# Three attention layers of a decoder as one flow of four heads a step

### Which function is being tuned?

```python
# layer 0: 16 heads of 16, 4 key/value heads, window mask (here the same as causal but for keys 128 or more back)
# layer 1: 8 heads of 32, keys and values from ctx_768 (8, 256, 192)
# layer 6: 16 heads of 16
q, k, v = h @ Wq + bq, src @ Wk + bk, src @ Wv + bv
scores = einsum('bhqd,bhkd->bhqk', q, k) / sqrt(dh)
att = softmax(where(mask, -1e9, scores))
out = einsum('bhqk,bhkd->bhqd', att, v) @ Wo + bo
```

### What was edited?

Layers 0, 1 and 6 leave `attention` for a new function `fours`. A step does four heads, one in each group of 32 partitions, with scores of head r in PSUM bank r; the transposes of heads 0 and 2 go to bank 4, of 1 and 3 to bank 5, the values product of all four to bank 6, and projections (q, k, v, out, transposed input: "items") one by one to bank 7. The slots of the items between the steps are laid out ahead. There are 32 steps for a 16-wide layer and 16 for the 32-wide one. The masked layer takes the maximum over the columns that the mask leaves, the order of heads in the packed weights is the natural one, and the two masks' full-size tiles move into the work tile.

```diff
         self.CS = self.per // 2
         self.wide = dh == 16 and not normed
         self.parts = 2 if dh == 16 else 1
-        self.order = [2 * g + j for j in range(2) for g in range(4)] if dh == 16 else list(range(self.per))
+        fours = dh == 16 and not normed and not selected
+        self.order = [2 * g + j for j in range(2) for g in range(4)] if dh == 16 and not fours else list(range(self.per))
         self.rows = max(dh, 32)
         self.G = heads // 2
...
-        self.triangle = sb("triangle", [P, 3 * P], BF16)
+        self.mask = {m: W[:, n * S:(n + 1) * S].bitcast(BF16).rearrange("p (q n) -> p q n", q=2)
+                     for n, m in enumerate(("causal", "window"))}
+        self.triangle = {m: sb(f"triangle_{m}", [P, 3 * P], BF16) for m in ("causal", "window")}
         self.before = sb("before", [P, 2, S])
         self.iota = sb("iota", [P, P])
         self.first8 = sb("first8", [P, NE, NE])
...
+class Fours:
+    def __init__(self, L):
+        self.NSU = L.H // 4
+        self.parts = L.parts
+        self.GT = B * self.NSU
+        self.items = []
+        self.at = {}
+        for u in range(-1, B):
+            plan = {}
+            if u < 0:
+                plan[-1] = [("hT", 0), ("hT", 1), ("k", 0), ("q", 0), ("v", 0)]
+            else:
+                for kind, v, slot in (("k", u + 1, 0), ("q", u + 1, 1 if self.NSU == 2 else 2),
+                                      ("v", u + 1, 2 if self.NSU == 2 else 4), ("o", u - 1, 2 * self.NSU - 1),
+                                      ("hT", u + 2, 2 * self.NSU - 1)):
+                    if 0 <= v < B:
+                        plan.setdefault(2 * u * self.NSU + slot, []).append((kind, v))
+            for slot in sorted(plan):
+                for kind, v in plan[slot]:
+                    self.at.setdefault(slot, []).append(len(self.items))
+                    self.items.append((kind, v, {"hT": "a", "k": "a", "q": "a", "v": "v", "o": "v"}[kind]))
+        self.first = len(self.at[-1])
+        self.last = len(self.items)
+        self.items.append(("o", B - 1, "v"))
...
+    def bank(self, n):
+        return n if n < self.first else 7
...
+    def pieces(self, u, i):
+        if u % 2 == 0:
+            return [x for x in range(5, 7) if (x - 5) * (self.NSU // 2) // 2 == i]
+        return [x for x in range(5) if x * self.NSU // 5 == i]
+def fours(k, layer):
+    nc, L = k.nc, ATTN[layer]
...
+    def ring(first, n):
+        return [k.W[:, first + b * n * S:first + (b + 1) * n * S].rearrange("p (c n) -> p c n", n=S) for b in range(2)]
+    QT = ring(0, 2 * parts)
+    KT = ring(2048, 2)
+    OT = ring(3072, 2)
+    V = [k.W[:, 4096 + b * 2048:4096 + b * 2048 + 2 * L.H * 32] for b in range(2)]
+    Pb = k.Pb[:].rearrange("p a b n -> p (a b n)").rearrange("p (r n) -> p r n", r=4)
+    PT = k.PT[:].rearrange("p a b n -> p (a b) n")
+    nm, sums, rs = (x[:].rearrange("p a b -> p (a b)").rearrange("p (s m) -> p s m", m=8) for x in (k.nm, k.sums, k.rs))
...
+    def head(g, r):
+        u, i = divmod(g, NSU)
+        c, j = divmod(i, parts)
+        return c, c * L.per + (2 * r + j if parts == 2 else r)
...
+    def tensor_item(pe, n):
+        kind, u, engine = F_.items[n]
+        out = k.ps[:, F_.bank(n), :]
+        a = u % 2
+        if n > F_.first:
+            engine = F_.items[n - 1][2]
+            pe.wait_ge(k.copied_v if engine == "v" else k.copied_a, F_.copied(n, engine))
...
+        @block.scalar
+        def _(act):
+            for n in F_.at[-1]:
+                scalar_item(act, n)
+            for g in range(GT + 1):
+                if g:
+                    act.wait_ge(k.pT_ready, 4 * g - 1)
+                    nc.scalar.activation(PT[:, 2, 0:used], k.ps[:, 4, 0:used], ACT.Copy).then_inc(k.pT_copied_a, 1)
+                ended = F_.ended(g)
+                if g == GT:
+                    values(act, ended)
+                if g < GT:
+                    for r in range(4):
+                        if r == 3 and ended:
+                            values(act, ended)
+                        act.wait_ge(k.negmax_ready, 4 * g + r + 1)
+                        if g:
+                            act.wait_ge(k.pT_ready, 4 * (g - 1) + r + 1)
+                        for qt in range(2):
+                            m = 2 * r + qt
+                            lo, hi = columns(qt)
+                            nc.scalar.activation(Pb[:, r, lo:hi], k.ps[:, r, lo:hi], ACT.Exp,
+                                                 bias=nm[:, g % 8, m:m + 1],
+                                                 accum_out=sums[:, g % 8, m:m + 1]).then_inc(k.probs_ready, 1)
+                    act.wait_ge(k.pT_ready, 4 * g + 2)
+                    nc.scalar.activation(PT[:, 1, 0:used], k.ps[:, 5, 0:used], ACT.Copy).then_inc(k.pT_copied_a, 1)
+                for half in range(2):
+                    for n in F_.slot(g, half):
+                        scalar_item(act, n)
+        @block.tensor
+        def _(pe):
+            def transpose_probs(g, r):
+                pe.wait_ge(k.probs_ready, 8 * g + 2 * r + 2)
+                if r >= 2 or g:
+                    pe.wait_ge(*{0: (k.pT_copied_a, 2 * g), 1: (k.pT_copied_v, 2 * g),
+                                 2: (k.pT_copied_v, 2 * g + 1), 3: (k.pT_copied_a, 2 * g + 1)}[r])
+                for n, (kt, qt) in enumerate(tiles):
+                    lo, hi = columns(qt)
+                    m = nc.tensor.transpose(k.ps[:, 4 + r % 2, n * P:(n + 1) * P],
+                                            Pb[:, r, lo + kt * P:lo + (kt + 1) * P], k.ident[:])
+                m.then_inc(k.pT_ready, 1)
+            for n in F_.at[-1]:
+                tensor_item(pe, n)
+            for g in range(GT + 1):
+                if g < GT:
+                    u, i = divmod(g, NSU)
+                    a = u % 2
+                    if i == 0:
+                        copies(pe, F_.ends("qk", u))
+                    if g:
+                        pe.wait_ge(k.probs_ready, 8 * g)
+                    if masked:
+                        for r in range(4):
+                            nc.tensor.matmul(k.ps[:, r, 0:used], k.identb[:], k.triangle[L.mask][:],
+                                             start=True, stop=False, skip_group_check=True)
+                    for qt in (1, 0):
+                        lo, hi = columns(qt)
+                        for r in range(4):
+                            rows = slice(32 * r, 32 * (r + 1))
+                            m = nc.tensor.matmul(k.ps[:, r, lo:hi], QT[a][rows, i, qt * P:(qt + 1) * P],
+                                                 KT[a][rows, i // parts, 0:hi - lo], start=not masked, stop=True,
+                                                 skip_group_check=masked)
+                            if qt == 0:
+                                m.then_inc(k.scores_ready, 1)
+                if g:
+                    for r in (2, 3):
+                        transpose_probs(g - 1, r)
+                for n in F_.slot(g, 0):
+                    tensor_item(pe, n)
+                if g:
+                    s = g - 1
+                    u, i = divmod(s, NSU)
+                    c, j = divmod(i, parts)
+                    chunk = u * L.NC + c
+                    if i == 0:
+                        copies(pe, F_.ends("v", u))
+                    if j == 0 and chunk:
+                        pe.wait_ge(k.av_normed, chunk)
+                    pe.wait_ge(k.pT_copied_v, 2 * s + 2)
+                    pe.wait_ge(k.pT_copied_a, 2 * s + 2)
+                    for kt in range(2):
+                        q0 = P * kt if masked else 0
+                        for r in range(4):
+                            h = head(s, r)[1]
+                            m = nc.tensor.matmul(k.ps[32 * r:32 * (r + 1), 6, q0:S],
+                                                 V[u % 2][:, (kt * L.H + h) * 32:(kt * L.H + h + 1) * 32],
+                                                 PT[:, r, kt * S:(kt + 1) * S - q0], start=kt == 0 and j == 0,
+                                                 stop=kt == 1 and j == parts - 1, skip_group_check=True)
+                    if j == parts - 1:
+                        pe.wait_ge(k.rexp_ready, 2 * (chunk + 1))
+                        for q in range(2):
+                            m = nc.tensor.transpose(k.ps[:, 6, S + q * P:S + (q + 1) * P], k.rexp[:, chunk % 2, q, :],
+                                                    k.ident[:])
+                        m.then_inc(k.av_ready, 1)
+                if g < GT:
+                    if g == 0:
+                        copies(pe, F_.ends("v", 0))
+                    for r in (0, 1):
+                        transpose_probs(g, r)
+                for n in F_.slot(g, 1):
+                    tensor_item(pe, n)
+            tensor_item(pe, F_.last)
...
+        @block.vector
+        def _(dve):
...
+            for n in F_.at[-1]:
+                vector_item(dve, n)
```

(263 more changed lines are left out.)

3 lines of the change are left out of this document (1 added, 2 removed).

### What did one profiled run look like?

How to read it: one execution, slowest core, us unless ns; L and a number is a source line. 1 busy time by engine, 2 the same in 40 slices (tenths; PEclk the granted TensorE clock), 3 DMA queues, 4 the chain that set the end, 5 groups by cost and what they waited for, 6 DMA issues and landing times. The chain is left out here.

```text
span 3710.4 us, 48639 instructions
## 1 busy us (share of the span) xinstructions
PE 3218.6 (87%) x17264; PEld 2082.5 (56%) x17292; DVE 1863.0 (50%) x4547; ACT 1417.8 (38%) x4738; POOL 215.5 (6%) x282
## 2 busy tenths in 40 slices
PE   7998876888899997879999999988999999962994
PEld 4555544444666664445556666664566666651662
DVE  5565575453555664436564556525555555652002
ACT  4554432332344542326564445400244444520110
POOL 1000001000000000000000000000000000013003
PEclk9999986886999996559999999998999999975997
DMA  1000001000000000010000000040000000041112
GB/s 49 0 0 17 9 17 47 0 0 0 22 3 5 3 1 15 0 47 1 0 0 32 3 5 3 7 198 0 25 1 1 1 2 14 5 181 48 57 57 79
DMA packets 22296, 88.56 MB, mean 24 GB/s; under 512 B 2479, under 2 KB 15502, under 8 KB 18689
## 3 DMA queue, kind: packets, MB, share of 16 engines
q1 hardware_dynamic: 19072, 79.04, 5.6%
q0 software_dynamic: 3072, 7.50, 0.7%
HBM read 72.74 MB, written 14.68 MB: 24 GB/s over the span
## 5 line engine op out<-in xcount | busy, mean ns | idle before, releaser
L794 ACT ACTIVATE Pb<-ps,nm 128x256 f32<-128x256 f32 (+1 forms) x768 | 326.3, 437 | 265.0 <-DVE nm L1067 183.0
L1361 ACT ACTIVATE Pb<-ps,nm 128x256 f32<-128x256 f32 (+1 forms) x896 | 397.2, 462 | 5.9 <-DVE nm L1447 4.7
L1067 DVE TENSOR_REDUCE nm<-ps 128x2 f32<-128x512 f32 (+1 forms) x448 | 236.3, 571 | 125.1 <-PE ps L883 123.5
L1353 ACT ACTIVATE PT<-ps 128x512 f32<-128x512 f32 (+1 forms) x224 | 126.9, 567 | 444.0 <-PE ps L1406 444.0
L1447 DVE TENSOR_REDUCE nm<-ps 128x2 f32<-128x512 f32 x320 | 205.9, 685 | 116.1 <-PE ps L1393 116.0
L1421 PE MATMUL ps<-PT,work 128*64 128x256 f32 (+1 forms) x1792 | 229.2, 376 | 37.2 <-DVE PT L1453 33.1
L900 PE MATMUL ps<-ident,Pb 128*128 128x128 f32 x1280 | 217.2, 299 | 37.1 <-ACT Pb L794 18.8
L1393 PE MATMUL ps<-work 64*128 64x256 f32 (+1 forms) x1792 | 240.6, 387 | 3.5 <-ACT Pb L1361 3.5
L1406 PE MATMUL ps<-ident,Pb 128*128 128x128 f32 x1664 | 230.7, 280 | 10.5 <-DVE Pb L1469 9.7
L1249 PE MATMUL ps<-hT,arena 128*128 128x256 f32 x896 | 220.2, 392 | 0.3 <-ACT hT L1291 0.2
L1406 PEld LDWEIGHTS ps<-ident,Pb 128*128 128x128 f32 x1664 | 178.0, 141 | 73.8 <-issue 33.5
(11 more groups left out here) (293 smaller groups left out, 4984.2 us busy)
## 6 DMA issues: line engine op xcount, KB each, us to landing
work<-moe SPq DMA_DIRECT2D x10, 2048.0 KB, 27.2
arena<-moe SPq DMA_DIRECT2D x6, 2048.0 KB, 13.7
arena<-w SPq DMA_DIRECT2D x2, 4224.0 KB, 12.9
cT<-ctxT SPq DMA_DIRECT2D x24, 192.0 KB, 2.9
arena<-w SPq DMA_DIRECT2D x1, 4096.0 KB, 12.1
xb<-work SPq DMA_DIRECT2D x2, 2048.0 KB, 9.1
Pb<-xb SPq DMA_DIRECT2D x8, 512.0 KB, 4.8
arena<-w SPq DMA_DIRECT2D x2, 1282.0 KB, 5.5
```

Of the source, the lines that this page charges most:

```text
L794: nc.scalar.activation(k.Pb[:, s % 2, m, 0:keys], k.ps[:, 2 * (s % 2) + j, q * S:q * S + keys], ACT.Exp, bias=k.nm[:, s, m:m + 1], accum_o ...
L1067: nc.vector.tensor_reduce(k.nm[:, s, 2 * j:2 * j + L.nt], src, AX.X, ALU.max, negate=True).then_inc(k.negmax_ready, 1)
L1361: nc.scalar.activation(probs(g, j, qt), k.ps[:, j, lo:hi], ACT.Exp, bias=k.nm[:, g % 16, m:m + 1], accum_out=k.sums[:, g % 16, m:m + 1]).t ...
```

### What were the times without the change?

| | us |
|---|---|
| median of 3 runs (3701.68 to 3711.76) | 3706.22 |
| the profiled execution, its own time | 3712.42 |
| span of its profile | 3710.4 |
| TensorE busy in it (87%) | 3218.6 |
| VectorE busy (50%) | 1863.0 |
| ScalarE busy (38%) | 1417.8 |

### What was expected?

The prediction took TensorE to bound layers 0, 1 and 6: 115 us from scores and values plus 55 us of idle, less 50 us of new waits, gave 120 us, so 3585 us, range 3525 to 3670 us.

### What happened to the run time?

Run time went down by 3.3%.

The changed kernel takes 3576.35 us (median of 4 runs, 3570.65 to 3600.09), the one before 3706.43 us (4 runs). The ratio is 0.9669, 95% interval 0.9629 to 0.9710. The two traced executions are 135.1 us apart, and the three layers that changed account for 119.9 us of that.

A forecast was written before the change was run, and what follows sets the result against it.

The forecast's parts named there:

- TensorE sets the pace: Layers 0, 1 and 6: TensorE bounds the old kernel, with some 3.1 us per two-head step in layer 6's steady part.
- part of the time of scores and values goes, 115 us: Layers 0, 1 and 6: four heads overlap as two do, saving 38, 26 and 51 us, 115 together.
- let the weight loads bound it: Four-head steps: weight loads may limit overlap, so scores were taken at 1.4 us and values at 1.2 us.
- 55 of 66 us of idle TensorE time go and 50 come back: Layers 0, 1, 6: projections moved between steps remove 55 us idle; new waits add 40 us of bubbles and 10 of queuing.
- items that queue on one bank: Projection items sharing one PSUM bank: their queuing was put at 10 us.
- one figure for every step: Each four-head step: some 4.5 us of transposes, values and projections against 3.8 us of exponentials, leaving a 0.5 us bubble.
- the next scores wait for all eight exponentials: Four-head steps: one set of score banks instead of two makes scores wait for exponentials, 3.8 us at 0.48 each.
- 115 + 55 - 50 = 120 us: Whole kernel: score and value savings plus removed idle, less added waits, give a 120 us gain.
- The way to the other side: Four groups overlap no better than two; single score banks cost 1.5 us a step, ending near 3770 us; slower: 0.07.

### Why was the prediction right?

The forecast was 3585 us, with a range of 3525 to 3670; measured were 3576 us, against 3706 before. The main cause of the gain is that four heads side by side take as little TensorE time as two. With scores and values put back to two heads at a time in the changed kernel, by issuing a full-height transpose between the pairs, the kernel took 3757 us, and the three changed layers went from 649.9 to 818.7 us. The forecast came so near by luck: two of its terms missed, in opposite directions and by the same amount.

- "TensorE sets the pace" was right for the kernel before: it was busy for 698.0 of 769.8 us in the three layers. Giving the changed kernel 172 us more of busy TensorE time, by the two heads at a time, cost 169 us.
- That part of the time of scores and values goes, 115 us, had the right mechanism, mis-sized. Their time is halved: scores from 164.4 to 87.0 us, values from 156.5 to 78.8, together 155 us. I had let the weight loads bound it, at 1.4 and 1.2 us for four heads; they don't. Four heads' scores take 1.15 us and their values 1.07 us, and the 16 weight loads of the scores take 0.74 us, as long as eight did before:

```profile
1794.13 0.74 PEld L1808 LDWEIGHTS ps<-work 32*128 32x128 f32 x16 [0.91 <-ACT Pb L1766]
```

- That 55 of 66 us of idle TensorE time go and 50 come back was wrong, and this is the step that failed. Idle time in the three layers rose from 71.8 to 115.6 us, by 44 us where the sum has a fall of 5. The changed kernel's TensorE waits in layers 0 to 6, the largest of the new code (total us, times, longest; L1802 are the mask's matmuls ahead of the scores in layer 0, L1808 the scores, L1833 the values, L1786 the transposed probabilities, L1606, L1616 and L1627 projections and transposed inputs, which share one PSUM bank):

```profile
PE ps L1833 <- DVE PT L1887: 27.7, 27, 1.5
PE ps L1802 <- ACT Pb L1766: 14.8, 24, 1.0
PE ps L1606 <- DVE X L1662: 12.8, 15, 0.9
PE ps L1616 <- ACT work L1642: 12.3, 7, 1.9
PE ps L1808 <- ACT Pb L1766: 11.0, 19, 0.8
PE ps L1606 <- PEq L212: 9.8, 2, 6.1
PE ps L1786 <- ACT Pb L1766: 8.7, 4, 3.5
PE ps L1627 <- DVE work L1667: 7.7, 6, 1.3
```

Before the next scores (L1802 and L1808) it waits for the last exponential, as foreseen, 26 us. The largest wait was not foreseen: 28 us before the values, for head 3's transposed probabilities, which VectorE copies behind two maxima (L1887). The copy itself takes 0.68 us, 18 us over the 27 waits, so the maxima ahead of it have at most the smaller part (an estimate). The items that queue on one bank (L1606 and L1616 behind a copy, L1627, and small ones) wait 36 us, where I had 10. So some 89 us came back, and not 50. The other 26 us of idle time lie mostly at the starts and ends of the layers; so of the old idle time some 45 us went, and not 55.

I had reckoned with one figure for every step: 4.5 us of other TensorE work, against 3.8 us of exponentials. But the work is not spread evenly. In layer 6 the steps with the k and v projection wait 0.51 us for the last exponential, that with the q projection 0.14, and that with the output projection 1.0 or 1.5 us before the values and 0.85 us for the bank.

- That the next scores wait for all eight exponentials was read rightly, but the way to them is longer than the exponentials. Where no projection stands in a step, one turn is this (start, duration, engine, line, changed kernel in layer 6; lines between are left out):

```profile
1795.30 0.69 DVE L1865 TENSOR_REDUCE nm<-ps 128x2 f32<-128x512 f32 x1 [1.54 <-PE ps L1808]
...
1795.90 0.60 ACT L1752 ACTIVATE PT<-ps 128x512 f32<-128x512 f32 x1 [1.33 <-PE ps L1786]
...
1796.39 0.47 ACT L1766 ACTIVATE Pb<-ps,nm 128x256 f32<-128x256 f32 x1
1796.61 0.68 DVE L1887 COPY PT<-ps 128x512 f32<-128x512 f32 x1
...
1799.09 0.42 ACT L1745 ACTIVATE ob<-ps 128x256 f32<-128x256 f32 x1
...
1799.81 0.52 ACT L1766 ACTIVATE Pb<-ps,nm 128x256 f32<-128x256 f32 x1
1800.26 0.65 ACT L1770 ACTIVATE PT<-ps 128x512 f32<-128x512 f32 x1
1800.47 0.53 PEld L1808 LDWEIGHTS ps<-work 32*128 32x128 f32 x12 [1.06 <-ACT Pb L1766]
```

The scores that began at 1794.13 give a maximum from 1795.30; ScalarE copies a transpose, then makes eight exponentials from 1796.39 to 1800.33 with the values' copy among them, and only then do the next scores begin, at 1800.47. The turn is 6.34 us: 2.26 us until the first exponential, 3.94 us of exponentials, 0.14 us to the scores. With one more ScalarE copy of 0.6 us in each step it was 0.49 us longer. The Trainium skill warns of this turn of the bottleneck in "TensorEngine Tiling (Array Packing)", PSUM Bottleneck: a faster TensorE may leave the copies out of PSUM as the limit; here it is the exponentials out of PSUM with the copies, in full in steps without a projection, and by 0.1 to 0.5 us of wait in most of the others of layer 6.

- "115 + 55 - 50 = 120 us" met the three layers' 119.9 us because two errors cancel: TensorE's busy time fell by 164 us rather than 115, and idle time rose by 44 rather than falling by 5. The traces are 135.1 us apart and the medians 130, and the rest lies outside: layers 2 and 3 were 20.5 us shorter in the trace, with the clock at half for 42 us less, layers 4 and 5 were 1.5 us longer and those behind layer 6 3.8 us. Nothing in the prediction stood for that; the range held it.
- The way to the other side, four heads that overlap no better than two with single banks for the scores, was put near 3770 us. The kernel with two heads at a time in the new form took 3757 us, so that was a fair picture. It had the waits at 1.5 us a step, 120 us; measured were 112.6 us of idle time in all.

### What carries over to other kernels?

Where matmuls use 32 rows or 32 columns of the array, try to issue four of them side by side, with nothing of full height between: going from two to four cost TensorE no time here, in fp32, for scores (1.13 and 1.15 us) and for values (1.06 and 1.07 us) alike. But such a change pays only where TensorE has other work for the time. Steps of scores, transposes and values alone went only from 12.98 to 12.41 us for eight heads; the gain came from the projections that moved in.

Reckon the waits step by step and not from the mean step: a mean step seemed to have enough other work to cover the exponentials, and yet 89 us of new waits came in steps with little work, before the values, and at a bank that several products share.

Trace the loop for copies of another chain that stand in an engine's order ahead of what the loop waits for: the values looked as if they were off it, but one ScalarE copy of their product stands ahead of head 3's exponentials, and at two heads at a time they cost 85 us.

### What did the runs show of the hardware?

TensorE's granted clock kept its own pattern in layers that the change doesn't touch. Layer 3 runs four pairs of batches, and each begins with TensorE idle for 9.1 to 9.5 us. In all eight traces the clock falls to half (1.2 GHz) within that gap, every time. Mostly it is back after 7 to 10 us. In some pairs it stays at half for 55 to 61 us, although TensorE is busy nearly all the time behind the gap (before, 600 to 660: 49.8 us busy in 60 with the gap among them, at a granted clock of 0.57). In the kernel before two pairs do so, beginning 119 and 372 us behind the start of layer 2; in the changed kernel one, at 274 us. From gap to gap a pair with a long stretch takes 98 us there (before, 114.3 to 212.2 us behind the start of layer 2), one without 77 to 78 us. The traces with the new form in layers 0 and 1 alone and in layer 6 alone repeat these lists almost to the microsecond, the first as after, the second as before. The long stretches began 4.6 to 5.0 us into the gap and the short ones 2.2 to 2.8, with one exception at 5.1; why, these runs don't show. One long stretch more or less goes with 20 us, about a sixth of what the whole change brought, so a comparison of whole times to within 1% here needs the clock of the stages beside it.

Going from an instruction group on 32 rows or columns to one on the full array, or back, costs some 0.09 us, which the profile shows as no idle time. Eight transposes take 0.93 us from start to start when a full-height projection follows (changed kernel, 1664.94 to 1665.87) and 1.02 to 1.03 us when the small values products follow (kernel before, 1754.59 to 1755.62). With both two at a time, four transposes take 0.49 us ahead of a projection (1910.73 to 1911.22) and 0.58 ahead of scores or values (1961.19 to 1961.77).
